# Byte words turned on VectorE with a DRAM hop, the gated FFN run in f32 inside the attention, and TensorE turns for the rest

**Trace summary.** How to read it: one execution, slowest core, us unless ns; L and a number is a source line. 1 busy time by engine, 2 the same in 40 slices (tenths; PEclk the granted TensorE clock), 3 DMA queues, 4 the chain that set the end, 5 groups by cost and what they waited for, 6 DMA issues and landing times. The chain is left out here.

```text
span 1493.9 us, 25305 instructions
## 1 busy us (share of the span) xinstructions
PE 1056.9 (71%) x7427; PEld 539.3 (36%) x7536; DVE 1174.2 (79%) x1984; ACT 929.9 (62%) x1042; POOL 705.6 (47%) x647
## 2 busy tenths in 40 slices
PE   1212268987996875677777777777777766999997
PEld 0111123333443331344444444444444433444443
DVE  6999768964665976999999999999999995333332
ACT  3777256882222565888888888888888872433332
POOL 2444010001333404888888988888888890000000
PEclk9975579998998996999999999999999997999999
DMA  8200273545553695665555555555555562343342
GB/s 337 71 28 14 66 190 94 136 136 160 113 116 64 156 252 151 116 118 115 113 119 119 111 117 114 111 116 116 118 114 113 115 125 112 80 101 80 86 100 74
DMA packets 474692, 175.07 MB, mean 117 GB/s; under 512 B 444448, under 2 KB 464928, under 8 KB 473504
## 3 DMA queue, kind: packets, MB, share of 16 engines
q1 hardware_dynamic: 461984, 153.28, 46.1%
q10 hardware_dynamic: 10944, 12.72, 2.6%
q0 software_dynamic: 1728, 8.65, 2.0%
HBM read 47.59 MB, written 16.91 MB: 43 GB/s over the span
## 5 line engine op out<-in xcount | busy, mean ns | idle before, releaser
L1252 DVE TENSOR_SCALAR_CACHE_REDUCE at_SS<-at_pS,at_NQS 128x1024 f32<-128x1024 f32 x512 | 622.5, 1280 | 5.0 <-PE at_pS L1178 0.7
L1339 ACT ACTIVATE at_E<-at_SS,at_nbias 128x2048 uint8<-128x2048 f32 x256 | 512.4, 2006 | 91.9 <-POOL at_nbias L1296 88.0
L1305 POOL CAST at_ET<-at_EP 128x2048 f16<-128x2048 uint8 x256 | 483.6, 1889 | 17.4 <-PE at_pO L1190 0.8
L1178 PE MATMUL at_pS<-KT,at_QT 128*128 128x512 bf16 x915 | 317.9, 423 | 182.5 <-DVE at_SS L1252 153.9
L1190 PEld LDWEIGHTS at_pO<-VI,at_ET 128*128 128x128 f16 x4096 | 183.9, 99 | 147.5 <-issue 38.8
L1190 PE MATMUL at_pO<-VI,at_ET 128*128 128x32 f16 x4096 | 184.9, 179 | 7.1 <-POOL at_ET L1305 7.1
L1443 PE MATMUL f_pG<-KT,f_XT 128*128 128x512 f16 (+1 forms) x768 | 156.8, 365 | 11.5 <-DMA f_XT<-f_XP 10.0
L1178 PEld LDWEIGHTS at_pS<-KT,at_QT 128*128 128x128 bf16 x1024 | 66.7, 100 | 250.8 <-DVE at_SS L1252 199.3
L1296 POOL TENSOR_SCALAR at_nbias<-at_low 128x1 f32<-128x1 f32 x256 | 73.3, 286 | 137.9 <-DVE at_SS L1252 127.8
L802 PE MATMUL kv_pKV<-kv_wkv,kv_CT 128*128 128x512 f32 x256 | 113.7, 603 | 12.9 <-DMA kv_CT<-in_ctx_cols 12.7
L1515 DVE TENSOR_TENSOR f_HF<-f_SG,f_pG 128x1408 f32<-128x1408 f32 x16 | 25.9, 1621 | 107.4 <-ACT f_SG L1478 107.4
(11 more groups left out here) (200 smaller groups left out, 1394.1 us busy)
## 6 DMA issues: line engine op xcount, KB each, us to landing
f_raw<-in_w POOLq DMA_DIRECT2D x12, 704.0 KB, 4.7
wkv_rawW<-in_w SPq DMA_DIRECT2D x2, 4096.0 KB, 18.8
q_scratch<-qr_QT SPq DMA_DIRECT2D x16, 512.0 KB, 3.1
at_QT<-q_scratch ACTq DMA_DIRECT2D x64, 128.0 KB, 2.7
w_scratch<-f_tern ACTq DMA_DIRECT2D x12, 352.0 KB, 2.3
KT<-w_scratch SPq DMA_DIRECT2D x1, 4224.0 KB, 12.7
X<-in_x SPq DMA_DIRECT2D x4, 1024.0 KB, 7.9
wkv_C<-in_ctx_cols SPq DMA_DIRECT2D x8, 512.0 KB, 3.9
```

What stands on the lines that cost most here:

```text
L1178: ins = nc.tensor.matmul(pS[:, half, 512 * w:512 * w + 512], QT[:, h, :], g.KT[:, h, lo:lo + 512], start=True, stop=True)
L1252: nc.vector.tensor_scalar(SS[:, h % RING, half * HALF:(half + 1) * HALF], pS[:, half, :], NQS[:, bass.ds(q, 1), h:h + 1].rearrange("p a h ...
L1305: nc.gpsimd.tensor_copy(ET[:, r], EP[:, r].bitcast(U8).rearrange("p c (q b) -> p c b q", b=2)).then_inc(unpacked, 1)
L1339: nc.scalar.activation(E[:, h % RING].rearrange("p (c q b) -> p c b q", b=2, q=P), SS[:, h % RING, :].rearrange("p (c b q) -> p c b q", b= ...
```

**Old kernel.**

- median of three runs: 1498.22 us (1493.87 to 1502.41)
- profiled execution: 1495.96 us, span 1493.9 us
- busy in the span: TensorE 1056.9 us (71%), VectorE 1174.2 (79%), ScalarE 929.9 (62%), GpSimd 705.6 (47%)
- mean granted TensorE clock: 0.903 of full speed
- DMA packets: 474,692, of which 444,448 under 512 B; 175 MB

**Computes.**

```python
# layer 0: a WKV recurrence as mixer, then an FFN with rounded activations and ternary weights
x = x + tanh(g_xattn[0]) * wkv(layernorm(x), ctx)
x = x + tanh(g_ffn[0]) * bit_ffn(layernorm(x), w1, w2)       # 512 -> 2048 -> 512, gelu
# layer 1: cross attention, 16 heads of 32, all 2048 rows against all 2048 context rows
q, k = fq_sym(q * scale, axis=-1), fq_sym(k, axis=-1)        # 8-bit steps
v = fq_sym(v, axis=2)
attn = fq_unsigned(softmax(q @ k.T))                         # 0..255 steps of the row's maximum
x = x + tanh(g_xattn[1]) * ((attn @ v) @ Wp + bp)
# layer 1 FFN: ternary weights (-1, 0, 1), activations not rounded, 512 -> 2 x 1408 -> 512
x1, x2 = h @ quantize(w1).T, h @ quantize(w2).T              # h = layernorm(x)
x = x + tanh(g_ffn[1]) * ((sigmoid(x1) * x2) @ quantize(w3).T)
```

**Patch.**

- The byte exponentials are turned by VectorE as 32-bit words in blocks of 32x32, written to DRAM and read back with the blocks in their places, in place of the DMA transpose. The keys are laid out in the order that this gives.
- The gated FFN runs inside the attention's loop, four row tiles at a time, in a written-out schedule of 342 slots. Its weights are kept in DRAM as f32 and come in piece by piece; it takes activations and weights in f32 and computes the hidden layer already turned. The sigmoid becomes a tanh. Half of X moves to DRAM to make room.
- The byte FFN, the keys and the queries are turned by TensorE and copied out of PSUM by ScalarE. GpSimd rounds the FFN's weights. The bias of the projection is added in the queries' stage.
- The divisions by the totals and all updates of X stay on VectorE, in other places of the order.

```diff
--- before.py
+++ after.py
...
         @block.gpsimd
         def _(pool):
...
             for k in range(SLICES):
+                whole = raw[:, k, :]
+                nc.gpsimd.tensor_scalar(whole, whole, winv[:, k:k + 1], ROUND, ALU.mult, ALU.add).then_inc(wshifted, 1)
+                pool.wait_ge(wshifted, k + 1)
+                nc.gpsimd.tensor_scalar(whole, whole, -ROUND, -1.0, ALU.add, ALU.max).then_inc(wfloored, 1)
+                pool.wait_ge(wfloored, k + 1)
+                nc.gpsimd.tensor_scalar(whole, whole, 1.0, None, ALU.min).then_inc(signed, 1)
...
-                    sp.dma_start_transpose(XT[:, j % 2], XQ[:, j % 2]).then_inc(xt_in[j % 2], 16)
...
-                    sp.dma_start_transpose(HT[:, i], HQ[:, i]).then_inc(ht_in[i], 16)
...
+                    if isinstance(n, int) and n == SIZING:
+                        pe.wait_ge(winv_step, 3)
+                    for c in range(DC):
+                        ins = nc.tensor.transpose(pXT[:, c, :], XQ[:, j % 2, c * P:(c + 1) * P], ident[:])
+                    ins.then_inc(x_turned, 1)
...
+                    m, i = n - 2, j % 2
+                    pe.wait_ge(hq, m + 1)
+                    if later(m, 1):
+                        pe.wait_ge(ht, m)
+                    for c in range(HC):
+                        ins = nc.tensor.transpose(pHT[:, c, :], HQ[:, i, c * P:(c + 1) * P], ident[:])
+                    ins.then_inc(h_turned, 1)
...
+                if live(n):
+                    act.wait_ge(x_turned, n + 1)
+                    if later(n, 2):
+                        act.wait_ge(h_summed, n - 1)
+                    nc.scalar.copy(XT[:, j % 2], pXT[:, 0:DC]).then_inc(xt, 1)
+                if live(n - 2):
+                    m, i = n - 2, j % 2
+                    act.wait_ge(h_turned, m + 1)
+                    if later(m, 2):
+                        act.wait_ge(o_summed, m - 1)
+                    nc.scalar.copy(HT[:, i], pHT[:]).then_inc(ht, 1)
...
+                    for h in range(HEADS):
+                        ins = nc.tensor.transpose(pKT[:, i, h, :], KP[:, i, h].rearrange("p k d -> p (k d)"), ident[:])
+                    ins.then_inc(k_turned, 1)
...
+                if live(n - 2):
+                    m, k = n - 2, (j - 2) % GRP
+                    act.wait_ge(k_turned, m + 1)
+                    nc.scalar.copy(columns[:, :, k, :, bass.ds((m - k) * 8, 32)],
+                                   pKT[:, j % 2].rearrange("p h (r b) -> p h b r", b=4)).then_inc(kt, 1)
...
-                    hold(qt_in[i], (m - i) * 8 + 16)
-                    sp.dma_start(q_scratch[bass.ds(m, 1)].rearrange("a p f -> p (a f)"),
-                                 QT[:, r].rearrange("p h r -> p (h r)")).then_inc(q_out[r], 16)
+                    m, r = n - 3, (j - 3) % GRP
...
+                    for piece in range(3):
+                        sp.dma_start(q_scratch[bass.ds(m, 1), :, piece * HD:(piece + 1) * HD, :].rearrange("a h d f -> (a h) d f"),
+                                     QT[:, r].rearrange("p c r -> p (c r)")).then_inc(q_out[r], 16)
...
+                    for c in range(DC):
+                        ins = nc.tensor.transpose(pQT[:, c, :], QP[:, 1 - i, c * P:(c + 1) * P], ident[:])
+                    ins.then_inc(q_turned, 1)
...
-                    act.wait_ge(qround, m + 1)
-                    for k in range(1, 3):
-                        ins = nc.scalar.copy(QP[:, i, :, k, :], QP[:, i, :, 0, :])
-                    ins.then_inc(qp, 2)
...
-LAG = 7
+RING = 3
+LAG = 6
 UNPACK_LAG = 3
...
-def attention(nc, g, Wp, bp, q_scratch, w_scratch):
...
+UNITS = NT * HEADS
+GROUP = 4
+WINDOW = GROUP * HEADS
+HC1 = HID1 // P
+WORDS = KEYS // 4
+TURN_LAG = 2
+NORM_AT = HEADS + LAG
+TURN_AT = NORM_AT + 2
+PROJECT_AT = TURN_AT + 1
+GAIN_AT = PROJECT_AT + 2
+STATS_AT = GAIN_AT + 3
+NORMALIZE_AT = (33, WINDOW + 4 - 16, WINDOW + 7 - 32, WINDOW + 18 - 48)
+X_TURN_AT = (WINDOW + 3, WINDOW + 6 - 16, WINDOW + 13 - 32, WINDOW + 20 - 48)
+UP_AT = WINDOW + 22
+DOWN_AT = 2 * WINDOW + 2
+PAIR = 9
+SLOTS = DOWN_AT + 2 * PAIR + (NT // GROUP - 1) * WINDOW + 2
+LOAD_AHEAD = 6
+DOWN_AHEAD = 5
+def at_slot(s, start, period, count):
+    k, rest = divmod(s - start, period)
+    return k if rest == 0 and 0 <= k < count else None
...
+def attention_and_ffn(nc, g, Wp, q_scratch, x_scratch, e_scratch, up_scratch, down_scratch, out):
...
-        E = t.sb("E", [P, RING, KEYS], U8)
-        EP = t.sb("EP", [P, RING, NT // 2, P], U16)
-        ET = t.sb("ET", [P, RING, NT // 2, 2, P], F16)
...
+        E = t.sb("E", [P, 2, KEYS], U8)
+        EW = t.sb("EW", [P, 2, WORDS], U32)
+        EP = t.sb("EP", [P, RING, WORDS], U32)
+        ET = t.sb("ET", [P, RING, 4, 4, P], F16)
...
+        HT = t.sb("HT", [P, HC1, GROUP * P])
...
+        XT = g.X[:, KEPT:KEPT + DC, :]
+        WR = g.X[:, KEPT + DC:KEPT + DC + 4, :].rearrange("p s n -> p (s n)")
         pS = t.ps("pS", [P, 2, HALF])
-        pO = t.ps("pO", [P, 2, 512])
-        pT = t.ps("pT", [P, DC, P])
-        pP = t.ps("pP", [P, D])
+        pO = t.ps("pO", [P, D])
+        pM = t.ps("pM", [P, D])
+        pG = t.ps("pG", [P, 2, D])
...
+        def head_of(u):
+            return u % 4 * 4 + u % HEADS // 4
...
+        def up_due(s):
+            grp, r = divmod(s - UP_AT, WINDOW)
+            return (grp, r // 4, r % 4) if 0 <= grp < NT // GROUP and r < 4 * HC1 else None
+        def down_due(s, half):
+            grp, r = divmod(s - DOWN_AT, WINDOW)
+            pair, r = divmod(r, PAIR)
+            if not 0 <= grp < NT // GROUP or pair > 1 or r == PAIR - 1:
+                return []
+            step, count = 2 * r + half, 2 * HC1
+            return [(grp, pair, i // 2, i % 2) for i in range(step * count // 16, (step + 1) * count // 16)]
...
+            def load_up(grp, j):
+                position = up_position(grp, j)
+                slot = position % 4
+                if position >= 4:
+                    sp.wait_ge(*used(position - 3))
+                sp.dma_start(WR[:, slot * D:(slot + 2) * D], up_scratch[j]).then_inc(w_in[slot], 16)
+            def load_down(grp, pair, j):
+                position = down_position(grp, pair, j)
+                slot = position % 4
+                sp.wait_ge(*used(position - 4))
+                sp.dma_start(WR[:, slot * D:(slot + 1) * D], down_scratch[:, j * D:(j + 1) * D]).then_inc(w_in[slot], 16)
+            for k in range(4):
+                load_queries(0, k)
...
+            for s in range(SLOTS):
...
+                if 0 <= late < UNITS:
+                    r = late % RING
+                    sp.wait_ge(ew_out[r], (late // RING + 1) * 16)
+                    if late >= RING:
+                        sp.wait_ge(unpacked, late - RING + 1)
+                    sp.dma_start(EP[:, r, :].rearrange("p (a f) -> p a f", a=4),
+                                 e_scratch[r].rearrange("(a i) (b f) -> (i b) a f", a=4, b=4)).then_inc(ep_in[r], 16)
+                late = s - TURN_LAG
+                if 0 <= late < UNITS:
+                    r = late % RING
+                    sp.wait_ge(turned, late + 1)
+                    if late >= RING:
+                        sp.wait_ge(ep_in[r], late // RING * 16)
+                    sp.dma_start(e_scratch[r], EW[:, late % 2, :]).then_inc(ew_out[r], 16)
+                if s % 4 == 0 and 4 <= s < UNITS - HEADS + 4:
+                    q, k = divmod(s - 4, HEADS)
+                    load_queries(q + 1, k // 4)
+                due = up_due(s + LOAD_AHEAD)
+                if due and due[2] == 0:
+                    load_up(*due[:2])
+                for half in range(2):
+                    for grp, pair, j, i in down_due(s + DOWN_AHEAD, half):
...
+            def scores(u, half):
...
+                    pe.wait_ge(qt_in[i // 4], u // HEADS * 16 + 16)
+                if u >= 1:
+                    pe.wait_ge(scaled, 2 * u + half - 1)
                 for w in range(2):
                     lo = half * HALF + 512 * w
...
+                    ins = nc.tensor.matmul(pS[:, half, 512 * w:512 * w + 512], QT[:, i, :], g.KT[:, head_of(u), lo:lo + 512],
                                            start=True, stop=True)
                 ins.then_inc(scored, 1)
...
+            def weigh(u, first, last):
+                q, h = u // HEADS, head_of(u)
                 if first == 0:
...
+                    pe.wait_ge(unpacked, u + 1)
+                    if u % HEADS == 0 and q:
+                        pe.wait_ge(normed, q)
+                o = pO[:, h * HD:(h + 1) * HD]
                 for k in range(first, last):
...
+                    ins = nc.tensor.matmul(o, ET[:, u % RING, k // 4, k % 4, :], g.VI[:, k, h * HD:(h + 1) * HD],
                                            start=(k == 0), stop=(k == NT - 1))
                 if last == NT:
                     ins.then_inc(weighed, 1)
...
+            def up(grp, j, part, half):
+                which, c = part // 2, part % 2 * 2 + half
```

(199 more changed lines are left out.)

730 lines of the change are left out of this document (262 added, 468 removed).

**Effect.** New time over old: 1.285, so slower.

The changed kernel takes 1924.66 us (median of four runs, 1919.12 to 1926.32) against 1496.05 (1493.12 to 1502.41): a ratio of 1.285, interval 1.280 to 1.290. It is slower by about 428 us, where 207 were forecast, and lies above the forecast range. The profiled execution took 1926.3 us, its span is 1924.5 us, the mean granted clock 0.847.

A forecast was written before the change was run, and what follows sets the result against it. VectorE was taken to bound slots 0 to 85, TensorE the rest: 271, 507, 170, 157 and 25 us make 1,130 in place of 954, 176 more; earlier stages add 30. Predicted 1,705 us, range 1,620 to 1,790.

The forecast's parts named there:

- Slower: Whole kernel: predicted 1,705 us, with a chance of 0.91 for slower, 0.04 for same and 0.05 for faster.
- the f32 price: Gated FFN: its f32 matmuls ask 470 us of TensorE, where 1,120 f16 matmuls took about 228.
- The first 86 slots: Slots 0 to 85: VectorE's two evictions 2.42 us, turn 0.6 and tile work about 0.15, 271 us in all.
- The 170 slots with attention and FFN work: Slots from 86 to the last score: TensorE needs 507 us in up slots; down phases and gaps add 170.
- The 130 slots with up matmuls: Up slots before unit 256: TensorE needs 3.9 us in each, 507 us in all.
- the 40 around the down phases: Two down phases and the gaps around them, between the up slots: they add 170 us.
- TensorE's own work in an up slot: Each up slot: scores 0.8, weighing 0.93, two f32 matmuls 1.78 and tile work 0.4, together 3.9 us.
- The tail of 176 f32 matmuls: Behind the last score: 157 us of matmuls with nothing to hide under, and 25 us of drains and waits.
- An f32 matmul of 512 columns: FFN matmuls on TensorE: 0.89 us each, taken from the key projection's 128 in 113.7 us; f16 took 0.20.
- The strongest way to end not slower: FFN's f32 matmuls: overlapping records make one cost 0.44 us, VectorE paces throughout, kernel about 1,490 us; faster 0.05, same 0.04.
- Earlier stages, 30 us more: Byte FFN and keys before the attention: added TensorE transposes, 20 and 16 per tile, cost 30 us.
- 954 us for the old attention and FFN: Old kernel from 540 us on: attention and FFN take 954 us, replaced by 1,130, which is 176 more.

**Why the prediction was wrong in size and only right in direction.**

The main cause of the slowdown is the way in which the bytes are turned: on VectorE, with a hop through DRAM (the turned bytes are written there and read back). With the DMA transpose put back, and with it a third byte buffer and the older order of the bytes, the kernel took 1651.5 us in place of 1926.3, 275 of the 428 us. 84 us came back from exchanging the order of the hop's two issues alone. How the other 191 divide between VectorE's turns (0.71 us a unit, 182 in all), the transfers, the byte buffer and the exponential, no run separates. The f32 FFN, which the prediction named as the cause, came second. f16 operands alone gave back 112 us, 82 of them in the tail, as the FFN's work behind the last eviction of scores is called; with the DMA transpose back and the rounding left out they gave about 185. The third is the rounding of the weights on GpSimd, 74 us. These shares overlap (275, 112 and 74 are more than 428), and with all three undone the kernel took 1407.1 us, less than before the change.

- **Slower: right.** 1496 to 1925 us. But the f32 price, the cost that the forecast rested on most, was not needed for it: with f16 operands the kernel was still slower, at 1814.6 us.
- **The first 86 slots, one unit of attention each and no FFN work, are VectorE's, 3.15 us each: wrong, 3.77 measured, 53 us.** The sum priced the turn (0.6, measured 0.71) and put the hop at nothing. SyncE, which issues the transfers, issues the read of a unit when its write has landed (3.3 us), and the next unit's write stands behind that read. VectorE was busy only 271 of the 324 us. With only these two issues exchanged the same 86 units took 3.29 us each, VectorE was busy 268 of 283 us, and the kernel took 84 us less. The DMA page of the Trainium skill ("DMA: Bandwidth & Descriptors", Rules for kernel authors) asks for this wait between a write and the read of what it wrote. No run here leaves it out; what the runs show is that its price depends on what is queued behind it, 213 us of waiting in these slots with the read first and 1.2 with the next unit's write first.
- **The 170 slots with attention and FFN work are TensorE's, 3.98 us each on average (677 us): wrong in cause and size, 4.39 measured, 70 us.** TensorE was busy 606 of 747 us there, and from 990 to 1100 us 52% of the chain of waits is the hop's write to DRAM. f16 operands in place of f32 took 249 us off TensorE's busy time and only 24 us off these slots. The 130 slots with up matmuls (rows to hidden layer), forecast at 3.9 us, took 4.13; the 40 around the down phases (hidden layer to output), forecast at 4.25, took 5.22. In 20 of those SyncE stood 47 of 104 us before loads of down weights that waited for TensorE to free their place, with the hop queued behind.
- **TensorE's own work in an up slot, 3.9 us: too high.** Only with the DMA transpose back did TensorE fill the shared slots, 573 of 585 us, at 3.44 us each, and the up slots at 3.30. Of its terms, the 0.93 us for weighing were the busy time of weight loads, which run beside matmuls; the weighing matmuls were busy 0.69. How far each other term was off is not settled, since busy times of matmuls overlap too: scores, weighing, the two f32 matmuls and the projection were busy 1.19, 0.69, 2.05 and 0.34 us of an up slot, 4.27 in 3.30. Too much for TensorE and nothing for the hop in part cancelled, which is luck.
- **The tail of 176 f32 matmuls, 157 us and 25 of drains and waits: right, 191 measured for 182.** f16 operands cut it to 110 us.
- **An f32 matmul of 512 columns costs 0.89 us: right on the whole, 1.0 measured** (532 us for 528), 13% more; an f16 one took 0.20 before the change, and 0.41 among the other work of the changed kernel.
- **The strongest way to end not slower, f32 matmuls at half their price and a kernel of 1,490 us: this could not have ended there.** With f16 matmuls, at 0.41 us below that half (0.44), the kernel took 1814.6 us.
- **Earlier stages, 30 us more: wrong, 89 us more up to the first eviction.** The 30 us stood for TensorE's transposes. With the rounding left out the first eviction of scores came at 596.9 us, and at 573.5 before the change, so all the other edits of these stages together cost 23. The other 66 us are the weights' rounding that moved from ScalarE to GpSimd, which the sum did not price at all. VectorE's operations out of SBUF were held while GpSimd's long ones ran: 5.09 us in place of 0.43. Without the rounding the byte FFN's stage took 172 us, as before the change, and not 237, and VectorE was busy 128 us in it and not 193. The page "SBUF — State Buffer" of the Trainium skill (section Who interferes with whom) says that GpSimd and VectorE's two-port modes share a port pair that one operation holds to its end; the trace agrees, since two held operations, of 5.09 and 5.16 us, end 0.28 us behind GpSimd's.
- **954 us for the old attention and FFN, from which the forecast of 1,130 was counted up: a slip of 33 us.** They began at 540 us, where the queries were still running, while the 1,130 us of the forecast began at the first eviction, which was at 573.5. The attention and FFN took 920 us before and 1,262 after.
- The misses add up to 224 us: 53 + 70 + 9 in the slots and the tail, 59 in the earlier stages, 33 in the comparison. By its terms (540, 30 and 1,130 us) the forecast is a span of 1,700 us, and the measured span is 1924.5.

What stays open: with the order of the hop exchanged, f16 operands and no rounding the shared slots still took 3.89 us, where VectorE has about 3.4 us of work. About two thirds of the excess lie in the 40 slots around the down phases, 4.98 us each; the 130 with up matmuls took 3.55. SyncE stood 49 of 101 us in 20 of those 40 before loads of down weights, with the hop queued behind. The same loads were no hindrance with the DMA transpose: with it, f16 operands and no rounding the 40 slots took 2.84 us each, and SyncE waited 13 us for room in all shared slots. That points to the hop and the loads being issued in turn by one engine, but no run took the loads away alone.

**What to carry to other kernels.**

Before work is given to an engine, look whether it is the one that sets the pace: 0.71 us of turning on a VectorE that had been busy 96% of the attention had nothing to hide under. With the hop's order put right the slots without FFN work took 3.29 us, and with the DMA transpose back 2.66. A hop through DRAM is priced by the order in which one queue issues its two halves, so issue the newer write ahead of the wait for the older one. Busy times of matmuls and weight loads that overlap do not add up to the time of a slot. And an operation moved to an idle GpSimd was not free here while VectorE worked out of SBUF beside it.

**What the runs showed of the hardware.**

- TensorE's granted clock over the slots without FFN work was 0.60 in the changed kernel, where TensorE was busy 211 of 324 us in short pieces between waits, and 0.87 with the DMA transpose (167 of 229 us); over the shared slots it was 0.96 (606 of 747 us) and 0.99 (573 of 585). The busy share alone does not tell it: the byte FFN's stage, busy 157 of 237 us, had 0.83. A pair of score matmuls took 1.03 us at the low level (1.2 GHz) and 0.60 before the change at the high one (2.4 GHz). The low level did not set the pace of the first 86 units: TensorE was idle 113 of the 324 us, and with the hop's order exchanged they took 3.29 us each at 0.62.
- ScalarE's exponential of 2,048 elements took 2.59 us when its bytes were written four apart, and 2.01 when two apart.
- GpSimd's operations on 1,408 f32 columns took 1.58 us (factor from a tile, then add), 5.10 (add a constant, then maximum with a constant) and 3.81 (minimum with a constant), medians beside VectorE's work.
